# Units 1 to 6 of each first softmax go through device memory into SBUF, and the first context follows unit 6

**Profiler page.** The page is one execution under the profiler, slowest core; times in us unless marked ns, Lnnn a source line. Parts: engine busy times, 40 slices in busy tenths (PEclk is TensorE's granted clock), DMA queues, the critical chain, the costliest instruction groups (busy, mean ns, idle before and its releaser), DMA issues.

```text
span 296.8 us, 4825 instructions
## 1 busy us (share of the span) xinstructions
PE 291.6 (98%) x1720; PEld 258.6 (87%) x1720; DVE 220.3 (74%) x431; ACT 161.6 (54%) x272; POOL 142.7 (48%) x185
## 2 busy tenths in 40 slices
PE   8999999999999999999999999999999999999995
PEld 7898988999988998888888888889998999888885
DVE  4796768787689989778975687697768995946632
ACT  2665766763443448616933686656443445924920
POOL 3435837497776548049033141564263145325523
PEclk9999999999999999999999999999999999999999
DMA  6991163358654000461231023346676200041002
GB/s 210 376 375 33 33 181 103 110 161 255 171 196 141 2 1 2 128 192 35 73 107 35 3 70 116 99 135 157 205 222 188 88 0 4 21 122 53 18 0 73
DMA packets 23864, 33.36 MB, mean 112 GB/s; under 512 B 2464, under 2 KB 19616, under 8 KB 23840
## 3 DMA queue, kind: packets, MB, share of 16 engines
q1 hardware_dynamic: 23840, 33.05, 36.7%
HBM read 18.89 MB, written 13.63 MB: 110 GB/s over the span
## 4 chain that ended last, share of the span: by engine, by line
PE 66%; DVE 14%; ACT 6%; DMA 5%; issue 4%; POOL 2%; SPq 2%; DVEq 0%; ACTq 0%; POOLq 0%
PE a_ps L1411 9%; PE s_ps L210 8%; PE s_ps L212 7%; PE s_ps L211 7%; PE a_ps L210 7%; PE a_ps L212 7%; PE a_ps L211 6%; DVE nmax L956 5%; DMA f32s<-turned 4%; PE a_ps L1410 4%; ACT prob L713 4%; DVE pt_lo L950 3%; DVE t_ps L934 2%; SPq L397 2%; PE s_ps L1188 2%
## 5 line engine op out<-in xcount | busy, mean ns | idle before, releaser
L713 ACT ACTIVATE prob<-s_ps,nmax 128x1024 f32<-128x1024 f32 x32 | 35.7, 1117 | 48.8 <-DVE nmax L956 46.9
L956 DVE TENSOR_REDUCE nmax<-s_ps 128x1 f32<-128x1024 f32 x32 | 38.9, 1215 | 5.9 <-PE s_ps L212 5.9
L698 ACT ACTIVATE pt_hi<-t_ps 128x512 fp32r<-128x512 f32 x60 | 33.8, 598 | 16.3 <-DVE t_ps L934 10.1
L1411 PE MATMUL a_ps<-w_two,pt_hi 128*128 128x512 f32 x120 | 41.7, 396 | 0.0
L950 DVE TENSOR_TENSOR pt_lo<-t_ps,pt_hi 128x512 fp32r<-128x512 f32 x60 | 38.5, 683 | 2.6 <-ACT pt_hi L698 2.0
L210 PE MATMUL s_ps<-k_hi,q_hi 128*128 128x512 f32 x96 | 37.8, 394 | 0.0
L212 PE MATMUL s_ps<-k_hi,q_lo 128*128 128x512 f32 x96 | 37.5, 391 | 0.0
L211 PE MATMUL s_ps<-k_lo,q_hi 128*128 128x512 f32 x96 | 37.5, 391 | 0.0
L210 PE MATMUL a_ps<-v_hi,pt_hi 128*128 128x256 f32 x128 | 36.4, 285 | 0.6 <-DVE pt_lo L950 0.5
L212 PE MATMUL a_ps<-v_hi,pt_lo 128*128 128x256 f32 x128 | 35.8, 280 | 0.0
L211 PE MATMUL a_ps<-v_lo,pt_hi 128*128 128x256 f32 x128 | 35.7, 279 | 0.0
(11 more groups left out here) (179 smaller groups left out, 750.6 us busy)
## 6 DMA issues: line engine op xcount, KB each, us to landing
turned<-prob SPq DMA_DIRECT2D x72, 128.0 KB, 2.4
f32s<-turned SPq DMA_DIRECT2D x16, 512.0 KB, 3.7
xn<-turned SPq DMA_DIRECT2D x6, 512.0 KB, 3.2
w_raw<-w_t SPq DMA_DIRECT2D x2, 1024.0 KB, 12.2
turned<-xn SPq DMA_DIRECT2D x16, 128.0 KB, 2.4
out<-x_all SPq DMA_DIRECT2D x16, 128.0 KB, 1.7
x_all<-x SPq DMA_DIRECT2D x3, 512.0 KB, 9.5
wmod_raw<-wmod SPq DMA_DIRECT2D x1, 1024.0 KB, 8.9
```

Source lines behind the costliest of these rows:

```text
L698: A(pt_hi[:, (u // 2) % 2, 4 * g:4 * g + 4, (u % 2) * P:(u % 2 + 1) * P], p_bank(b, u, g)[:, :].rearrange("p (t n) -> p t n", n=P), ACT.Co ...
L713: A(dst, src, ACT.Exp, bias=nmax[:, u:u + 1], accum_out=rsum[:, u:u + 1]).then_inc(exp_ready, 1)
L956: V.tensor_reduce(nmax[:, u:u + 1], s_ps[u % 2][:, :], AX.X, ALU.max, negate=True).then_inc(nmax_ready, 1)
L1411: last = M(o[:, :].rearrange("p (v n) -> p v n", v=2), gt_hi[:, c, n], w2_two[:, :, c, :], start=c == 0, stop=c == HC - 1)
```

**Old kernel.**

| | before |
|---|---|
| median of 3 runs | 299.82 us |
| profiled execution, its time / its span | 298.67 / 296.8 us |
| TensorE (PE) busy | 291.6 us, 98% |
| VectorE (DVE) busy | 220.3 us, 74% |
| ScalarE (ACT) busy | 161.6 us, 54% |
| GpSimd (POOL) busy | 142.7 us, 48% |
| granted TensorE clock, mean | 0.999 |
| first softmax of batch 0, 50 to 60 us: PE / DVE / ACT busy | 10.00 / 8.08 / 6.30 us |
| chain that ended last, share of the span | PE 66%, DVE 14%, ACT 6%, DMA 5%, issue 4% |

**Reference program.**

```python
Q_cam, K_cam, V_cam = Q[:, :, :128], K[:, :, :128], V[:, :, :128]
base_A   = softmax(einsum('bsd,btd->bst', Q_cam, K_cam) * SCALE)          # first softmax
cam_ctx  = einsum('bst,btd->bsd', base_A, V_cam)                           # first context
cam_bias = einsum('bsd,btd->bst', tanh(cam_ctx * cam_gate), K_cam) * (SCALE * layer_weight)
final    = softmax(einsum('bse,bte->bst', Q, K) * SCALE + cam_bias)        # second softmax
context  = einsum('bst,bte->bse', final, V)
...
```

**Change tried.** Units 1 to 6 of each first softmax now go through device memory (before: 2, 4, 6). A unit that comes back this way is turned by VectorE into SBUF (`pt_raw`, the same place as `pt_lo`), copied from there by ScalarE to the high part, and the low part is then the subtraction on VectorE, in place. A unit of the first softmax is one piece of 128x1024 in all three steps; one of the second softmax is two pieces. The contexts of the first softmax stand at steps 6, 8, 9, 11, ahead of the other fillers of their step. The reads back alternate between two landing buffers.

```diff
-DMA_CAM = ((2, 4, 6), (2, 4, 6))
+DMA_CAM = ((1, 2, 3, 4, 5, 6), (1, 2, 3, 4, 5, 6))
+CTX_AT = (6, 8, 9, 11)
...
-        pt_hi, pt_lo = (sb(f"pt_{n}", [P, 2, T, 2 * P], F32R) for n in ("hi", "lo"))
+        pt_hi = sb("pt_hi", [P, 2, T, 2 * P], F32R)
+        with raw_pt:
+            pt_raw = sb("pt_raw", [P, 2, T, 2 * P], scope=raw_pt)
+        pt_lo = sb("pt_lo", [P, 2, T, 2 * P], F32R)
...
-            late = {5 + 2 * p: [("ctx", p)] for p in range(T // 2)}
-            return work.get(s, []) + prep.get(s, []) + late.get(s, [])
+            late = {s: [("ctx", p)] for p, s in enumerate(CTX_AT)}
+            return late.get(s, []) + work.get(s, []) + prep.get(s, [])
...
+        def pieces(u):
+            return 1 if u < T else 2
...
+        def unit_at(a, u, g=0):
+            n = T // pieces(u)
+            return a[:, (u // 2) % 2, g * n:(g + 1) * n, (u % 2) * P:(u % 2 + 1) * P]
...
-                return 2 if t[0] == "p" and t[2] < T else t[2] % 2
+                return 2 - DMA_CAM[t[1]].index(t[2]) % 2 if t[0] == "p" and t[2] < T else t[2] % 2
...
+            def sent_high(b, u):                                   # ScalarE
+                for g in range(pieces(u)):
+                    wait(act, turned_ready, b, dma_turn(b, u, g))
+                    A(unit_at(pt_hi, u, g), unit_at(pt_raw, u, g), ACT.Copy).then_inc(sthi_ready, 1)
...
-                    if s - 3 < T and by_dma(b, s - 3):
-                        prob_high(b, s - 3)
+                    if s - 3 < T and by_dma(b, s - 3):
+                        sent_high(b, s - 3)
...
             def turn_probs(b, u):                                  # VectorE
-                turn(("p", b, u), "p", (2 * u, 2 * u + 1), t_psum)
+                d, count = back("p", b, u)
+                dve.wait_ge(probs_back[d], count)
+                if u >= T + 4:
+                    wait(dve, pv_psum, b, u - 4 - T + 1)
+                elif u >= 4:
+                    wait(dve, ctx_psum, b, (u - 4) // 2 + 1)
+                for g in range(pieces(u)):
+                    V.transpose(unit_at(pt_raw, u, g).rearrange("p t (i c) -> p i t c", i=Q),
+                                landing(d).rearrange("p (i g t r) -> p g i t r", i=Q, g=pieces(u), r=32)[:, g, :, :, :])\
+                        .then_inc(turned_ready, 1)
+
+            def sent_low(b, u):
+                for g in range(pieces(u)):
+                    wait(dve, sthi_ready, b, dma_turn(b, u, g))
+                    V.tensor_tensor(unit_at(pt_lo, u, g), unit_at(pt_raw, u, g), f(unit_at(pt_hi, u, g)), ALU.subtract)\
+                        .then_inc(stlo_ready, 1)
...
-                    if s >= 2 and not (s - 2 < T and by_dma(b, s - 2)):
-                        prob_low(b, s - 2)
+                    if s - 2 in DMA_UNITS:
+                        sent_low(b, s - 2)
+                    elif s >= 2 and not by_dma(b, s - 2):
+                        prob_low(b, s - 2)
...
                     if s - 3 < T and by_dma(b, s - 3):
                         turn_probs(b, s - 3)
-                        prob_low(b, s - 3)
+                        sent_low(b, s - 3)
```

More of the change, by code:

```diff
@@ L41, in adaln_block_kernel @@
     ctx = ExitStack()
-    raw, raw_w1, raw_w2 = ExitStack(), ExitStack(), ExitStack()
+    raw, raw_w1, raw_w2, raw_pt = ExitStack(), ExitStack(), ExitStack(), ExitStack()
     with ctx:
@@ L176, in adaln_block_kernel @@
         pnorm_ready = lsem("pnorm_ready", T)
-        t_psum = lsem("t_psum", 2 * UNITS - 2)
+        on_pe = UNITS - len(DMA_CAM[0]) - len(DMA_UNITS)
+        t_psum = lsem("t_psum", 2 * on_pe - 2)
         apart_psum = lsem("apart_psum", 2)
-        pthi_ready = lsem("pthi_ready", 2 * UNITS)
-        ptlo_ready = lsem("ptlo_ready", 2 * UNITS)
+        pthi_ready = lsem("pthi_ready", 2 * on_pe)
+        ptlo_ready = lsem("ptlo_ready", 2 * on_pe)
+        turned_ready = lsem("turned_ready", len(DMA_CAM[0]) + 2 * len(DMA_UNITS))
+        sthi_ready = lsem("sthi_ready", len(DMA_CAM[0]) + 2 * len(DMA_UNITS))
+        stlo_ready = lsem("stlo_ready", len(DMA_CAM[0]) + 2 * len(DMA_UNITS))
         ctx_psum = lsem("ctx_psum", T // 2)
@@ L246, in adaln_block_kernel, with by_dma, pe_units, dma_turn @@
                       "wvp": wv_lo_ready, "gate": gate_copied, "row": row_added}
[L248 to L253, removed]
+        def by_dma(b, u):
+            return ("p", b, u) in TRIPS
+        def pe_units(b):
+            return [u for u in range(UNITS) if not by_dma(b, u)]
         def turned_by(b, u, g=1):
-            return 2 * turn_order(b).index(u) + g + 1
+            return 2 * pe_units(b).index(u) + g + 1
         def psum_by(b, u, g=1):
-            return 2 * [v for v in turn_order(b) if v != APART].index(u) + g + 1
+            return 2 * [v for v in pe_units(b) if v != APART].index(u) + g + 1
+        def pieces(u):
+            return 1 if u < T else 2
+        def dma_turn(b, u, g=None):
+            units = (*DMA_CAM[b], *DMA_UNITS)
+            return sum(pieces(v) for v in units[:units.index(u)]) + (pieces(u) if g is None else g + 1)
+        def unit_at(a, u, g=0):
+            n = T // pieces(u)
+            return a[:, (u // 2) % 2, g * n:(g + 1) * n, (u % 2) * P:(u % 2 + 1) * P]
         T_JOBS = []
@@ L267, in adaln_block_kernel @@
                 T_JOBS += [(0, "mod", 1)]
-            T_JOBS += [(b, "p", 2 * u + g) for u in turn_order(b) if u != APART for g in range(2)] + [(b, "h", r) for r in range(4, 8)]
+            T_JOBS += [(b, "p", 2 * u + g) for u in pe_units(b) if u != APART for g in range(2)] + [(b, "h", r) for r in range(4, 8)]
         T_READ_OUT = {"p": ptlo_ready}
@@ L327, in slot @@
             return d, same[-2] if len(same) > 1 else None, len(same)
-        def by_dma(b, u):
-            return ("p", b, u) in TRIPS
         def landing(d):
@@ L410, in send_probs, with landing_free @@
                 write_rows(TRIPS.index(("p", b, u)), prob[:, u % 3, :])
+            def landing_free(trip):
+                before = slot(trip)[1]
+                if before is None:
+                    return
+                kind, b, n = before
+                if kind == "p":
+                    wait(sp, turned_ready, b, dma_turn(b, n))
+                else:
+                    wait(sp, ht_psum, b, 2 * n + 2)
             def fetch_probs(b, u):
-                if by_dma(b, u - 2) and u not in (T, T + 1):
-                    wait(sp, t_psum, b, psum_by(b, u - 2))
-                elif u >= T:
+                landing_free(("p", b, u))
+                if u == T:
                     wait(sp, qklo_ready, b, 8)
-                elif b == 0:
+                if b == 0 and u == DMA_CAM[0][0]:
                     wait(sp, ht_psum, 0, 4)
@@ L426, in send_norm @@
                 write_rows(k, xn[:, :, :].rearrange("p t e -> p (t e)"))
[L427 to L431, removed]
+                landing_free(TRIPS[k])
                 read_rows(k)
@@ L771, in _ @@
                         softmax_exp(b, s)
-                    if s >= 2 and not (s - 2 < T and by_dma(b, s - 2)):
+                    if s - 2 in DMA_UNITS:
+                        sent_high(b, s - 2)
+                    elif s >= 2 and not by_dma(b, s - 2):
                         prob_high(b, s - 2)
@@ L925, in v_low, with turn_norm @@
                     .then_inc(vlo_ready, 1)
-            def turn(trip, kind, jobs, signal):
-                d, count = back(*trip)
+            def turn_norm(b, n):
+                d, count = back("h", b, n)
                 dve.wait_ge(probs_back[d], count)
                 for g in range(2):
-                    if (w := read_out(T_JOBS, T_READ_OUT, (trip[1], kind, jobs[g]))) is not None:
+                    if (w := read_out(T_JOBS, T_READ_OUT, (b, "h", 2 * n + g))) is not None:
                         dve.wait_ge(*w)
-                    V.transpose(t_bank(trip[1], kind, jobs[g])[:, :].rearrange("p (a i c) -> p i a c", a=TH, i=Q),
+                    V.transpose(t_bank(b, "h", 2 * n + g)[:, :].rearrange("p (a i c) -> p i a c", a=TH, i=Q),
                                 landing(d).rearrange("p (i g a r) -> p g i a r", i=Q, g=2, a=TH)[:, g, :, :, :])\
-                        .then_inc(signal, 1)
+                        .then_inc(ht_psum, 1)
             def turn_probs(b, u):
-                turn(("p", b, u), "p", (2 * u, 2 * u + 1), t_psum)
-            def turn_norm(b, n):
-                turn(("h", b, n), "h", (2 * n, 2 * n + 1), ht_psum)
+                d, count = back("p", b, u)
[13 more added lines that the diff above has]
+                        .then_inc(stlo_ready, 1)
             def prob_low(b, u):
@@ L1362, in transpose_probs, with low_part @@
                     last.then_inc(apart_psum if u == APART else t_psum, 1)
+            def low_part(b, u):
+                if by_dma(b, u):
+                    wait(pe, stlo_ready, b, dma_turn(b, u))
+                else:
+                    wait(pe, ptlo_ready, b, turned_by(b, u))
```

(5 more changed lines are left out.)

**After the run.** The changed kernel takes 332.69 us (median of 4 runs, 330.99 to 332.91) against 299.48 us for the kernel before: ratio 1.11, 95% interval 1.1051 to 1.1148. It is 33.2 us slower.

The account below looks back on a forecast made before the run. TensorE was taken as full, but the first softmax as bound by waits through VectorE and ScalarE: about 13.5 us a batch, 27 in all, on 299.8 gives about 327 us; predicted 326 us, range 316 to 335.

Parts of the forecast that it names:

- TensorE's saved turnings, put at 5.2 us and held lost in stalls: First softmax: TensorE no longer turns units 1, 3 and 5, 0.87 us each, 5.2 us in two batches, lost in stalls.
- TensorE stalls because scores wait for the exponential two units back: First softmax: scores wait for the exponential two units back, so TensorE can't run ahead and stalls; no separate size given.
- One step of VectorE at 6.45 us: First softmax: maximum to reciprocal 2.65, turning 1.31, wait for ScalarE's copy 1.2, subtraction 1.29: 6.45 us a step.
- Six such steps and 3 us for the projections' low parts, about 42 us: Row maxima of units 4 to 10: six steps 38.7 us, low parts in steps 4 to 6 about 3: 42 instead of 28.
- Nothing later gives it back: After the first softmax TensorE is dense again, so the loss of about 13.5 us a batch stays.
- The way to the other side, 294.6 us: Rival: VectorE's loop overlaps better, TensorE stays the only limit, 5.2 us come off; faster by over 0.3%: chance 0.05.

**Why the prediction was right, and where it was short.**

The main cause: units 1 to 6 of each first softmax (a unit is 128 of its rows) now come back through memory, and VectorE, which takes a unit's row maximum, turns an earlier one and subtracts its low part in a fixed order, waits twice in most steps: 1.27 us for ScalarE's exponential (nothing is left to do in between) and 1.12 us for ScalarE's copy of a whole unit. The way from unit 4's row maximum to unit 10's grew from 27.96 to 44.72 us in batch 0 and to 43.64 us in batch 1; together 32.4 us, of 33.2 us measured (299.48 to 332.69 us). From 44.64 to 76.78 us the chain that ended last holds work of VectorE and ScalarE alone. Taking away the copy wait, by turning each unit in two pieces, gave 7.0 us back; moving the subtraction into the wait for the exponential, which takes away both, gave 10.9 us back.

It is not the only cause. A second limit, the later first context, ends just below the first, and with only units 2, 4 and 6 through memory and all else as changed the kernel still took 317.42 us, 18.2 us more than before. So more than half of the loss is there without the three units more, and in the changed kernel the second limit is hidden behind VectorE's waits.

- *TensorE's saved turnings, put at 5.2 us and held lost in stalls.* They don't show in the time. TensorE's busy share fell from 98% to 90%, and its busy time even rose from 291.6 to 297.0 us with 48 instructions fewer, as matmuls ran at the lower clock behind its stalls.
- *TensorE stalls because scores wait for the exponential two units back.* TensorE did stall, but the trace names other releasers: 17.0 us for GpSimd's query update (GpSimd adds the first context's result to the queries before unit 8, the first of the second softmax, can be scored) and 8.5 us for low parts of VectorE. Unit 6's exponential was done at 58.4 us; unit 8's scores started at 63.37 us, when the queries were there. This step of the prediction had the wrong wait.
- *One step of VectorE at 6.45 us.* The step from unit 7's row maximum to unit 8's measured 6.07 us (64.23 to 70.30), with the two waits at 1.27 and 1.12 us: right in kind, too large by 0.4 us.
- *Six such steps and 3 us for the projections' low parts, about 42 us.* It was 44.72 and 43.64 us, and that the sum came so near is in part luck, as two of its errors nearly cancel. Six steps of 6.07 us are 36.4 us, 2.3 us less than the prediction's; but the low parts took about 5 us a batch, not 3 (5.2 and 4.9 us: what the first three steps took beyond 6.07 us, without the delays named next). The kernel before showed 1.5, 1.7 and 1.1 us in these steps, 4.2 us, between the reciprocal and what follows the low parts. The sum also left out three delays. Subtractions took 1.77, 1.52 and 1.51 us instead of 1.23 us when GpSimd worked beside them (1.77, 1.26 and 1.50 us in batch 1). The first unit back from memory made VectorE wait 0.72 us in batch 0. And in the step of unit 9 ScalarE's copy stood behind a late third context, a wait of 2.21 instead of 1.12 us (2.52 us in batch 1). These come to 2.9 us in batch 0 and 2.2 us in batch 1.
- *Nothing later gives it back.* Held: these six steps of both batches make 32.4 of the 33.2 us.
- *The change's other half was not priced.* The prediction left the later first context out. Put alone into the kernel before, it took 312.5 us, 13.6 us more: TensorE has nothing to do between unit 7's and unit 8's scores and waits for GpSimd's query update. In the changed kernel this wait is even 8.50 us, but unit 8's scores ended 1.9 us before VectorE was free for them, so it added nothing up to there. That the forecast came close without this term is luck: 1.9 us of slack separated it from a limit that it did not name. Costs of this kind can't simply be added. With three units through memory, the landing in SBUF alone cost 6.6 us (305.47 us), the late context alone 13.6 us, and both together 18.2 us. The second limit also is why moving the subtraction gave back 10.9 us and not the 28 us that VectorE's two waits are worth in all: VectorE then waited 2.29, 1.89 and 3.56 us for scores.
- *The way to the other side, 294.6 us,* needed VectorE's waits to overlap with other work. With the subtraction moved they did, and the kernel still took 321.77 us; no run came near 294.6 us.

What stays open: a kernel with six units and the contexts behind the other fillers, as they stood before, was not run, nor one with VectorE's waits filled and the query update brought forward. So how the loss parts between the two limits with six units, and whether the 5.2 us can be had at all, is not shown.

**What to carry to other kernels.**

Before giving an engine's work to another, write down the receiving engine's round in its program order, waits included, and not only its busy share: VectorE was 74% busy before and 70% after, and still set the pace. Work that is dropped from an in-order engine may have been filling a wait; look at what stood in that gap. And when a limit is taken away, look for the wait that ended just before it (here 1.9 us): it caps what can be won. Here waits worth some 28 us gave back 10.9 us.

**What the runs showed of the hardware.**

A subtraction on VectorE with both inputs in SBUF (128x1024) takes 1.23 us, but 1.77 us when it starts beside a tensor-tensor instruction of GpSimd. GpSimd's timeline of the changed kernel:

```profile
62.01 0.40 POOL L529 TENSOR_SCALAR q_hi<-th 128x256 fp32r<-128x256 f32 x1
62.50 0.72 POOL L531 TENSOR_TENSOR q_lo<-th,q_hi 128x256 fp32r<-128x256 f32 x1
...
74.96 0.72 POOL L527 TENSOR_TENSOR th<-th,q_hi 128x256 f32<-128x256 f32 x1
75.78 1.25 POOL L529 TENSOR_SCALAR q_hi<-th 128x256 fp32r<-128x256 f32 x1
```

GpSimd's 0.72 us began at 62.50, VectorE's subtraction at 62.54, and the latter took 0.54 us more. The other way round, GpSimd's L529 began at 75.78 inside VectorE's subtraction (75.25 to 76.77) and took 1.25 us instead of the 0.40 us that it took at 62.01. The Trainium skill, page "SBUF — State Buffer", section "Who interferes with whom", says that a VectorE instruction with two SBUF inputs contends with a GpSimd instruction that reads SBUF, that the port they share is an exclusive lock, and that the order of issue decides which of them is blocked. The trace agrees: the one that started second lost these 0.54 and 0.85 us. The kernel before subtracted from PSUM there, and its two halves took 1.29 us together (at 50.13 us) with GpSimd's tensor-tensor instructions beside them.

The granted clock fell to 0.50 (1.2 GHz) behind the stall of 8.50 us, and unit 8's scores, twelve matmuls of 512 columns, took 5.0 us (63.37 to 68.38) where unit 9's twelve took 2.7 us (71.21 to 73.93). In the third context it was 0.50 again: its 24 matmuls took 4.05 us (76.87 to 80.92) where those of the second took 2.83 us (68.38 to 71.21). An estimate from these rows: the 1.2 us between them are about the 1.1 us by which ScalarE's copy came late in that step. With the late context alone in the kernel before, the wait of 5.10 us was followed by the same lower pace: matmuls started 0.43 us apart instead of 0.22 us.
